# First mixture of experts: 23 units of 256 rows in place of 39 tiles of 128

## Chip, core and metric

One core of a Trainium2 chip runs the whole network as one program. The metric is the device time of one execution in microseconds, as the median of several runs. One profiled execution of the kernel before the change gives the trace. TensorE, VectorE, ScalarE and GpSimd are the engines; in the rows they are PE (its weight loads PEld), DVE, ACT and POOL, and SP is the engine that issues most of the loads and stores. A name with a q (DVEq) is the instruction queue of that engine.

## What is computed

The input is 4096 rows (8 x 512) of 128 fp32 values. Four blocks follow each other, each with a residual sum and a layer norm: a long convolution with gating, a top-1 mixture of experts, an attention-like block, and a top-2 mixture of experts with a capacity. The change is in the second block:

```python
logits = xf @ gate_w.T + gate_b
top1 = jnp.argmax(logits, axis=-1)
for e in range(8):
    h = jax.nn.relu(xf @ w1[e].T + b1[e])     # 128 -> 512
    y = h @ w2[e].T + b2[e]                   # 512 -> 128
    out = out + jnp.where((top1 == e)[:, None], y, 0)
```

## The kernel before

Each engine has a program of its own, in an order written by hand, and they meet at semaphores. The blocks lie one after the other in time, since each needs all rows of the one before.

*Routing.* At the end of the first block each row is sent by an indirect DMA of GpSimd to a slot of its expert in device memory (`x1_slots`, L1502). Each expert has its own area there. `plan2` on VectorE (L971 to L996) makes from the counts a table: for each of 39 tiles of 128 rows its expert and the place of its rows. 39 is what 4096 rows and 8 experts can need at most; tiles that are left over read a tile of padding rows, whose row number is out of bounds, so that nothing of them is written back. SP writes padding behind each expert's last row (L403).

*First experts (the stage of the change).* Tiles go two by two through 20 turns, the last with one tile; `blocks` unrolls the first and the last turns and loops over the others four at a time. In a turn, for the tiles u = 0 and 1:
- SP loads an expert-slot number from the table and then 128 rows into a ring of four (`rows_in2`, L391 and L392), one transfer for each tile.
- TensorE transposes the rows (L642), multiplies them with the four chunks of up weights (`up2`, L650), and later the hidden values with the down weights (`down2`, L658). Its order is: both `up2` of the next turn, `down2` of tile 0, transposes of the turn after next, `down2` of tile 1.
- ScalarE copies the transposed rows out (`got_rows`, L1298), does the ReLU (L1303) on what VectorE gave it, and copies the up weights of tile 1 to a fixed place (`weights2`, L1309).
- VectorE adds the up bias (`hidden2`, L1004), copies the up weights of tile 0 (L1014), copies the row numbers (L1027), and adds the down bias (L1030). The biases and the down weights are read in place, at an address computed from the expert's number, which each engine loads from the table (L268).
- GpSimd sends the results back to their rows by an indirect DMA for each tile (L1556, `scatter`), from a ring of two turns.

The hidden values (`hid`, `hidT`) and the transposed rows (`gotT`) have one place for each u. When all scatters have landed, SP reads the results back (`results2`, L418) and the third block begins.

*Second experts.* The last block has 40 turns of 256 rows, all units of known experts: rows in from two buffers (L433), merged (L1162), transposed (L773), copied out by ScalarE as 128x256 (L1416), multiplied up as four matmuls of 256 columns (L782), a Gelu on 128x512 twice (L1422), multiplied down (L791), scaled (L1176) and scattered (L1556). Transposed rows and hidden values have two places each, which alternate between turns. SP's read-back after it is L451.

Of the kernel before, what the change touches and what calls it, by code (L numbers as in the profile page):

```python
# [25 lines left out]
ds = bass.ds  # L26
# [24 lines left out]
TILES0 = N // P + E  # L51
SLOTS0 = N + P
NO_TILE = E * SLOTS0 // P
TURNS2 = TILES0 // 2
# [5 lines left out]

SCATTERED4 = (("scat4a", 0), ("scat4b", 0), ("scat4c", 0), ("scat2a", 16 * TILES0 // 2),
              ("scat2b", 16 * TILES0 // 2 - 16))
# [11 lines left out]
plan2 table2 st_pad back2 row2a row2b row2c row2d rows_t2 x2 w_in2a w_in2b up2 hid2 relu2 down2 y2 scat2a scat2b  # L74
# [15 lines left out]
def build(nc, t):  # L90
    with ExitStack() as ctx:
# [9 lines left out]
        x1_slots = nc.dram_tensor("x1_slots", ((NO_TILE + 1) * P, ROW), F32).ap()  # L101
# [11 lines left out]
        first_tile = sb("first_tile", [P, E])  # L113
        expert_no = sb("expert_no", [P, E])
        tile_no = sb("tile_no", [P, TILES0])
# [58 lines left out]
        def places(buffer, *shapes):  # L174
# [15 lines left out]
        w1, gotT = places(km_b1[:], [E * H], [2, P])  # L190
        w2, = places(prod[:], [E * HC, D])
        b1 = sb("b1", [P, E * HC])
        w1_now, = places(dft[:], [2, 2, H])
        b2, = places(acc[:], [E * D])
        plan_a, plan, y, wkv = places(
            kspec[:], [TILES0, E], [3, TILES0], [RING4, 2, D], [GB, D])
        hid, hidT = places(eo[:], [2, H], [2, HC, P])
# [3 lines left out]
        expert_of = sb("expert_of", [P, TILES0])  # L201
        experts_of = sb("experts_of", [P, TURNS2], I32)
        column_of = sb("column_of", [P, TILES0], I32)
# [39 lines left out]
        def blocks(engine, turns, size, turn):  # L243

            for q in range(size):
                turn(0, q, size)
            with engine.Fori(1, turns // size - 1) as i:
                for q in range(size):
                    turn(i, q, size)
            for q in range(size):  # L250
                turn(turns // size - 1, q, size - 1 - q)
# [9 lines left out]

        def tiles_in(j):

            return range(1 if isinstance(j, int) and j == TURNS2 - 1 else 2)

        def experts(engine, j):

            both = engine.value_load(experts_of[0:1, ds(j, 1)], min_val=0, max_val=E * E - 1)  # L268
            return both % E, both // E
# [71 lines left out]
        def _(sp):  # L341
# [57 lines left out]
            sp.dma_start(x1_slots[NO_TILE * P:, :], no_rows[:]).then_inc(s["st_pad"], 16)  # L399
            sp.wait_ge(s["plan2"], 2)  # L400
            for e in range(E):
                last = sp.value_load(tiles_i[0:1, 0, e:e + 1], min_val=P - 1, max_val=N + P - 1)
                sp.dma_start(x1_slots[ds(last + (e * SLOTS0 - P + 1), P), :], no_rows[:]).then_inc(s["st_pad"], 16)  # L403
# [8 lines left out]
            sp.wait_ge(s["scat2a"], 16 * TILES0 // 2)  # L412
            sp.wait_ge(s["scat2b"], 16 * TILES0 // 2 - 16)
# [49 lines left out]
        def _(pe):  # L463
# [172 lines left out]
            def row_transposes2(i, q, ahead):  # L636

                j, slot = i * 4 + q + ahead, (q + ahead) % 4
                pe.wait_ge(s["row2" + "abcd"[slot]], (i + (q + ahead) // 4 + 1) * 32)
                for u in range(2):  # L640
                    wait(pe, s["x2"], j * 2 + u - 1)
                    nc.tensor.transpose(bank[6 + u][:, 0:P], rows2[:, slot, u, 0:D], ident[:]) \  # L642
                        .then_inc(s["rows_t2"], 1)

            def up2(j, a, u):
# [1070 lines left out]
```

## Time and profile before

| | |
|---|---|
| Median of 3 runs | 709.55 us (708.76 to 710.51) |
| Profiled execution, its own time | 704.73 us |
| Span of the profile, first to last instruction | 702.9 us |
| Mean granted TensorE clock | 0.867 |
| TensorE busy | 517.0 us (74%) |
| VectorE, ScalarE, GpSimd busy | 330.0, 278.8, 344.5 us (47%, 40%, 49%) |

The profiled execution is one execution, so what is summed from its rows stands against its own 704.73 us, and 1.83 us of that lie outside the span. Busy time of TensorE is modelled at the ends of matmuls, which overlap in the pipeline. Idle time of an engine that bounds nothing costs nothing.

### The profile page before, as it was taken

What the parts mean: (1) busy time and instruction counts of PE and PEld (TensorE: products, weight loads), DVE (VectorE), ACT (ScalarE), POOL (GpSimd) and SP (SyncE); (2) the same over time, 40 slices, a digit from 0 to 9 for tenths busy, and PEclk for the clock granted to TensorE, in tenths of its full rate; (3) what the DMA queues carried; (4) which work ended last, traced back from release to release, by engine and by line L of the source; (5) the groups of instructions that cost most, each with busy time, mean ns of one, the idle gap of its engine ahead of it and who ended that gap; (6) DMA issues with size and microseconds to landing.
All of it is one profiled execution on the core that took longest, in us unless ns stands there. A gap on an engine that the chain in (4) does not pass through costs nothing.

```text
span 702.9 us, 10995 instructions
## 1 busy us (share of the span) xinstructions
PE 517.0 (74%) x2974; PEld 421.1 (60%) x2975; DVE 330.0 (47%) x1040; ACT 278.8 (40%) x683; POOL 344.5 (49%) x366
## 2 busy tenths in 40 slices
PE   4989998989968339888817677651079999999900
PEld 2735746648547238888815556441069999999800
DVE  2237286595575515545417576552023333333336
ACT  3333344343001114445426657841024444444407
POOL 2227254574643523443443247877714555555555
PEclk9999999999989659999969777955579999999955
DMA  8699900000132121211130001111134443344175
GB/s 319 227 307 341 358 1 1 23 8 30 32 119 72 48 69 47 62 51 46 44 99 22 0 13 44 39 51 51 54 100 134 124 133 124 119 120 134 40 212 157
DMA packets 62398, 69.83 MB, mean 99 GB/s; under 512 B 7520, under 2 KB 55402, under 8 KB 61458
## 3 DMA queue, kind: packets, MB, share of 16 engines
q1 hardware_dynamic: 55442, 56.57, 26.1%
q0 software_dynamic: 6912, 12.75, 5.5%
q8 instruction: 19, 0.31, 0.2%
q14 instruction: 25, 0.20, 0.1%
HBM read 38.85 MB, written 32.00 MB: 101 GB/s over the span
## 4 chain that ended last, share of the span: by engine, by line
PE 53%; issue 14%; DVE 11%; POOL 11%; ACT 5%; DMA 4%; SPq 1%; POOLq 0%; DVEq 0%; ACTq 0%
PE bank L782 10%; PE bank L791 10%; PE bank L650 6%; PE bank L516 5%; PE bank L658 5%; PE bank L497 4%; POOL second L1607 3%; PE bank L600 2%; PE bank L707 2%; POOL x_slots L1502 2%; DVE acc L826 2%; DVE prod L838 2%; ACT eo L1351 1%; POOL first L1607 1%; PE bank L773 1%
## 5 line engine op out<-in xcount | busy, mean ns | idle before, releaser
L1556 POOL DMA_INDIRECT back<-kspec,back x119 | 116.0, 975 | 147.9 <-DVE kspec L1030 57.3
L791 PE MATMUL bank<-spec,folded 128*128 128x128 f32 x640 | 83.9, 275 | 0.0
L791 PEld LDWEIGHTS bank<-spec,folded 128*128 128x128 f32 x640 | 80.6, 192 | 2.0
L782 PE MATMUL bank<-km_b,spec 128*128 128x256 f32 x320 | 78.0, 388 | 1.1 <-ACT km_b L1416 1.1
L1176 DVE TENSOR_SCALAR kspec<-bank,gated 128x128 f32<-128x128 f32 x80 | 28.1, 351 | 102.4 <-PE bank L791 102.4
L1422 ACT ACTIVATE folded<-bank 128x512 f32<-128x512 f32 x80 | 47.8, 597 | 62.6 <-PE bank L782 62.6
L516 PE MATMUL bank<-dft,spec 128*128 128x256 f32 x256 | 60.9, 390 | 10.6 <-POOL spec L1473 10.3
L782 PEld LDWEIGHTS bank<-km_b,spec 128*128 128x128 f32 x320 | 58.8, 194 | 8.5 <-issue 0.9
L497 PE MATMUL bank<-eo,dft 128*128 128x512 f32 x128 | 59.4, 610 | 2.8 <-DVE conv L850 2.1
L516 PEld LDWEIGHTS bank<-dft,spec 128*128 128x128 f32 x256 | 48.4, 195 | 20.4 <-POOL spec L1473 11.9
L838 DVE TENSOR_TENSOR prod<-bank,kspec 128x512 f32<-128x512 f32 x64 | 39.7, 682 | 31.3 <-PE bank L497 29.5
L650 PE MATMUL bank<-km_b,dft 128*128 128x128 f32 x312 | 46.2, 295 | 8.8 <-issue 8.5
L650 PEld LDWEIGHTS bank<-km_b,dft 128*128 128x128 f32 x312 | 39.9, 201 | 14.3 <-issue 12.8
L1004 DVE TENSOR_TENSOR eo<-bank,b 128x512 f32<-128x512 f32 x39 | 26.8, 691 | 45.6 <-PE bank L650 41.7
L826 DVE SCALAR_TENSOR_TENSOR acc<-bank,taps,acc 128x511 f32<-128x511 f32 (+2 forms) x48 | 35.8, 746 | 21.0 <-ACT acc L1228 19.9
L1480 POOL TENSOR_TENSOR gated<-conv,zs 128x512 f32<-128x512 f32 x16 | 20.4, 1274 | 48.2 <-DVE conv L850 48.2
L497 PEld LDWEIGHTS bank<-eo,dft 128*128 128x128 f32 x128 | 24.1, 195 | 30.4 <-issue 27.9
L1303 ACT ACTIVATE eo<-eo 128x512 f32<-128x512 f32 x39 | 24.5, 630 | 43.7 <-DVE eo L1004 22.7
L658 PE MATMUL bank<-prod,eo 128*128 x312 | 41.1, 275 | 0.0
L1162 DVE SCALAR_TENSOR_TENSOR gated<-xs,conv,gated 128x130 f32<-128x130 f32 x80 | 24.5, 348 | 32.3 <-DMA xs<-second 31.5
L773 PE MATMUL bank<-ident,gated 128*128 128x128 f32 x80 | 15.8, 281 | 31.3 <-DVE gated L1162 31.3
L658 PEld LDWEIGHTS bank<-prod,eo 128*128 128x128 f32 x312 | 37.9, 192 | 0.2 <-issue 0.2
(196 smaller groups left out, 970.4 us busy)
## 6 DMA issues: line engine op xcount, KB each, us to landing
second<-blank SPq DMA_DIRECT2D x1, 5280.0 KB, 22.8
first<-blank SPq DMA_DIRECT2D x1, 5280.0 KB, 38.1
gated<-first SPq DMA_DIRECT2D x40, 132.0 KB, 2.1
xs<-second SPq DMA_DIRECT2D x40, 132.0 KB, 2.2
back<-blank SPq DMA_DIRECT2D x1, 4096.0 KB, 33.6
zs<-back SPq DMA_DIRECT2D x6, 512.0 KB, 7.3
gated<-x_slots SPq DMA_DIRECT2D x40, 66.0 KB, 1.8
km_b<-in_kernel_dft SPq DMA_DIRECT2D x3, 768.0 KB, 9.4
```

What stands on the lines that cost most here:

```text
L497: ins = nc.tensor.matmul(bank[2 * (f % 2) + part][:], fm[:, kind, m, (f % 2) * P:(f % 2 + 1) * P], eo[:, (0 if even else 2) + m, :], start ...
L516: ins = nc.tensor.matmul(dst[:, 0:HL], spec[:, f, part, cols], im[:, f, part, :], start=(f == 0), stop=(f == FT - 1))
L650: ins = nc.tensor.matmul(bank[u][:, c * P:(c + 1) * P], w1_now[:, a, u, c * P:(c + 1) * P], gotT[:, u, :], start=True, stop=True)
L658: ins = nc.tensor.matmul(bank[4 + u][:, 0:D], hidT[:, u, c, :], w2[:, ds(e * HC + c, 1), :].rearrange("p a d -> p (a d)"), start=(c == 0), ...
L782: ins = nc.tensor.matmul(bank[4 * a + c // 2][:, (c % 2) * 2 * P:(c % 2 + 1) * 2 * P], fc[:, u, c * P:(c + 1) * P], pairT[:, a, :], start= ...
L791: ins = nc.tensor.matmul(bank[2 + k][:, 0:D], hid1[:, a, c, k * P:(k + 1) * P], proj[:, u, c, :], start=(c == 0), stop=(c == HC - 1))
L826: nc.vector.scalar_tensor_tensor(out=acc[:, a, back:], in0=bank[4][:, 0:L - back], scalar=taps[:, h, TAPS - 1 - back:TAPS - back], in1=acc ...
L838: ins = nc.vector.tensor_tensor(prod[:, f % 2, k, :].rearrange("p (b c) -> p b c", b=GB), src[:].rearrange("p (b c) -> p b c", b=GB), kspe ...
L1176: nc.vector.tensor_scalar(y[:, p % RING4, u, :], bank[2 + u][:, 0:D], rows4[:, p % RING4, u, D + 1:D + 2], None, ALU.mult).then_inc(s["y4" ...
L1422: nc.scalar.activation(hid1[:, u, 2 * c:2 * c + 2, :].rearrange("p c t -> p (c t)"), bank[4 * u + c][:], ACT.Gelu).then_inc(s["gelu4"], 1)
L1556: nc.gpsimd.indirect_dma_start(out=dst, out_offset=bass.IndirectOffsetOnAxis(ap=back[:, q, u:u + 1], axis=0), in_=y[:, buffer, u, :], in_o ...
L1607: nc.gpsimd.indirect_dma_start(out=(first3, second3)[k], out_offset=bass.IndirectOffsetOnAxis(ap=pos3[:, i % 2, k, m:m + 1], axis=0), in_= ...
```

## The change

A unit is now 256 rows (`W`) of one expert. There are 23 turns, one unit each (16 full ones and 7 for the rests of the experts). The place of the two tiles of a turn is taken by one transfer of 256 rows, two rows to a partition; two transposes into one bank and one copy of 128x256; four up matmuls with 256 columns; four biased ReLUs of 128x256 on ScalarE, straight out of the accumulators; and twice four down matmuls. Up weights, down weights and both biases of the unit's expert are copied by VectorE to fixed places, two of each, so that only VectorE and SP read the table. Hidden values and transposed rows alternate between two places. Padding behind an expert is 256 rows. The diff, cut to its core:

```diff
-TILES0 = N // P + E
+W = 2 * P
+TURNS2 = N // W + E - 1
...
     def rows_in2(i, q, ahead):
         j, slot = i * 4 + q + ahead, (q + ahead) % 4
-        wait(sp, s["rows_t2"], (j - 3) * 2)
+        wait(sp, s["rows_t2"], j - 3)
         wait(sp, s["back2"], j - 3)
-        for u in range(2):
-            column = sp.value_load(column_of[0:1, ds(j * 2 + u, 1)], min_val=0, max_val=NO_TILE)
-            sp.dma_start(rows2[:, slot, u, :], x1_slots[ds(column * P, P), :]) \
-                .then_inc(s["row2" + "abcd"[slot]], 16)
+        column = sp.value_load(column_of[0:1, ds(j, 1)], min_val=0, max_val=NO_PAIR)
+        sp.dma_start(rows2[:, slot], x1_slots[ds(column * W, W), :].rearrange("(p u) c -> p u c", u=2)) \
+            .then_inc(s["row2" + "abcd"[slot]], 16)
...
+    def up2(j, a):
+        pe.wait_ge(s["x2"], j + 1)
+        pe.wait_ge(s["w_up2"], j * 2 + 1)
         for c in range(HC):
-            ins = nc.tensor.matmul(bank[u][:, c * P:(c + 1) * P], w1_now[:, a, u, c * P:(c + 1) * P], gotT[:, u, :],
-                                   start=True, stop=True)
-        ins.then_inc(s["up2"], 1)
+            if c % 2 == 0:
+                wait(pe, s["relu2"], j * 2 - 3 + c // 2)
+            ins = nc.tensor.matmul(bank[4 * a + c // 2][:, (c % 2) * W:(c % 2 + 1) * W],
+                                   w1_now[:, a, c * P:(c + 1) * P], gotT[:, a, :], start=True, stop=True)
+            if c % 2 == 1:
+                ins.then_inc(s["up2"], 1)
...
+    def down2(j, a, k):
+        pe.wait_ge(s["relu2"], j * 2 + 2)
+        pe.wait_ge(s["w_down2"], j * 2 + 1)
+        wait(pe, s["y2"], j * 2 + k - 1)
         for c in range(HC):
-            ins = nc.tensor.matmul(bank[4 + u][:, 0:D], hidT[:, u, c, :],
-                                   w2[:, ds(e * HC + c, 1), :].rearrange("p a d -> p (a d)"),
-                                   start=(c == 0), stop=(c == HC - 1))
+            ins = nc.tensor.matmul(bank[2 + k][:, 0:D], hidT[:, a, c, k * P:(k + 1) * P],
+                                   w2_now[:, a, c, :], start=(c == 0), stop=(c == HC - 1))
...
     def turn2(i, q, left):   # TensorE
         j = i * 4 + q
         if left >= 1:
-            for u in tiles_in(j + 1):
-                up2(j + 1, (q + 1) % 2, u)
-        down2(j, 0, e[0])
+            up2(j + 1, (q + 1) % 2)
+        down2(j, q % 2, 0)
         if left >= 2:
             row_transposes2(i, q, 2)
-        for u in tiles_in(j)[1:]:
-            down2(j, u, e[u])
+        down2(j, q % 2, 1)
...
+    def up_weights2(j, a, e):   # VectorE
+        wait(v, s["up2"], j * 2 - 2)
+        nc.vector.tensor_copy(w1_now[:, a, :], w1[:, ds(e * H, H)]).then_inc(s["w_up2"], 1)
+        wait(v, s["relu2"], j * 2 - 2)
+        nc.vector.tensor_copy(b1_now[:, a, :], b1[:, ds(e * HC, HC)]).then_inc(s["w_up2"], 1)
+
+    def down_weights2(j, a, e):
+        wait(v, s["down2"], j * 2 - 2)
+        nc.vector.tensor_copy(w2_now[:, a], w2[:, ds(e * HC, HC), :]).then_inc(s["w_down2"], 1)
+        wait(v, s["y2"], j * 2 - 2)
+        nc.vector.tensor_copy(b2_now[:, a, :], b2[:, ds(e * D, D)]).then_inc(s["w_down2"], 1)

     def turn2(i, q, left):
         j, a, k = i * 4 + q, q % 2, i * 2 + q // 2
-        e = held[q] if q else experts(v, j)
-        if left >= 1:
-            held[q + 1] = experts(v, j + 1)
-            for u in tiles_in(j + 1):
-                hidden2(j + 1, u, held[q + 1][u])
         if left >= 2:
-            weights2(j + 2, a)
+            e = expert_at(j + 2)
+            up_weights2(j + 2, a, e)
         wait(v, s[("scat2a", "scat2b")[a]], k * 32)
-        v.wait_ge(s["row2" + "abcd"[q]], (i + 1) * 32)
+        v.wait_ge(s["row2" + "abcd"[q]], (i + 1) * 16)
         nc.vector.tensor_copy(back[:, q, :], ids2[:, q, :]).then_inc(s["back2"], 1)
-        for u in tiles_in(j):
+        v.wait_ge(s["w_down2"], j * 2 + 2)
+        for u in range(2):
             v.wait_ge(s["down2"], j * 2 + u + 1)
-            nc.vector.tensor_tensor(y[:, a, u, :], bank[4 + u][:, 0:D], b2[:, ds(e[u] * D, D)], ALU.add) \
+            nc.vector.tensor_tensor(y[:, a, u, :], bank[2 + u][:, 0:D], b2_now[:, a, :], ALU.add) \
                 .then_inc(s["y2"], 1)
+        if left >= 2:
+            down_weights2(j + 2, a, e)
...
     def relu2(j, u):   # ScalarE
+        wait(a, s["down2"], j * 2 - 2)
+        a.wait_ge(s["w_up2"], j * 2 + 2)
+        for c in range(HC):
+            if c % 2 == 0:
+                a.wait_ge(s["up2"], j * 2 + c // 2 + 1)
+            ins = nc.scalar.activation(hidT[:, u, c, :], bank[4 * u + c // 2][:, (c % 2) * W:(c % 2 + 1) * W],
+                                       ACT.Relu, bias=b1_now[:, u, c:c + 1])
+            if c % 2 == 1:
+                ins.then_inc(s["relu2"], 1)

     def turn2(i, q, left):
         j = i * 4 + q
         if left >= 1:
-            relu2(j + 1, 0)
+            relu2(j + 1, (q + 1) % 2)
         if left >= 2:
-            for u in range(2):
-                got_rows(j + 2, u)
-        if left >= 1 and len(tiles_in(j + 1)) > 1:
-            relu2(j + 1, 1)
-        if left >= 2:
-            weights2(j + 2, q % 2)
+            pair_rows2(j + 2, q % 2)

+    pair_rows2(0, 0)
+    relu2(0, 0)
+    pair_rows2(1, 1)
     blocks(a, TURNS2, 4, turn2)
```

## Rows read from the trace of the kernel before

**Rows 1.** Windows: engine busy times, granted clock, DMA share, GB/s.

```profile
264.00:347.00 83.00, 74.46 (x605) 69.80 (x604) 42.12 (x108) 38.77 (x89) 33.26 (x34) 1.00 0.19 51
515.00:660.00 145.00, 144.48 (x984) 135.36 (x984) 46.33 (x150) 63.83 (x154) 71.51 (x74) 0.99 0.40 119
```

**Rows 2.** Timeline, first experts, one turn: start, duration, engine, line.

```profile
303.79 1.13 PE L650 MATMUL bank<-km_b,dft 128*128 128x128 f32 x8
303.94 0.63 ACT L1303 ACTIVATE eo<-eo 128x512 f32<-128x512 f32 x1 [0.22 <-PE bank L658]
304.80 0.62 ACT L1309 COPY dft<-km_b 128x512 f32 x1 [0.23 <-issue]
...
305.51 1.13 PE L650 MATMUL bank<-km_b,dft 128*128 128x128 f32 x8 [0.59 <-issue]
```

**Rows 3.** Timeline, first experts, start and end.

```profile
253.36 8.13 SPq L392 DMA_DIRECT2D gated<-x_slots  x8
256.42 0.66 PE L642 MATMUL bank<-ident,gated 128*128 128x128 f32 x2 [16.32 <-DMA gated<-x_slots]
...
261.57 2.70 PE L650 MATMUL bank<-km_b,dft 128*128 128x128 f32 x16
...
346.29 1.14 PE L650 MATMUL bank<-km_b,dft 128*128 128x128 f32 x8
...
354.34 13.17 SPq L418 DMA_DIRECT2D xT<-back  x4
```

**Rows 4.** Timeline, second experts, one turn.

```profile
582.97 1.89 PE L782 MATMUL bank<-km_b,spec 128*128 128x256 f32 x8
584.03 0.60 ACT L1422 ACTIVATE folded<-bank 128x512 f32<-128x512 f32 x1 [1.22 <-PE bank L782]
...
584.90 0.60 ACT L1422 ACTIVATE folded<-bank 128x512 f32<-128x512 f32 x1 [0.27 <-PE bank L782]
...
586.08 0.37 ACT L1416 COPY km_b<-bank 128x256 f32<-128x256 f32 x1 [0.59 <-PE bank L773]
...
586.59 1.60 PEld L782 LDWEIGHTS bank<-km_b,spec 128*128 128x128 f32 x8
586.70 1.89 PE L782 MATMUL bank<-km_b,spec 128*128 128x256 f32 x8
```

**Rows 5.** The page's DMA issues: count, KB each, median us to landing.

```profile
gated<-first SPq DMA_DIRECT2D x40, 132.0 KB, 2.1
...
gated<-x_slots SPq DMA_DIRECT2D x40, 66.0 KB, 1.8
```

**Rows 6.** Timeline, second experts, start and end.

```profile
513.39 0.69 PE L773 MATMUL bank<-ident,gated 128*128 128x128 f32 x2 [31.29 <-DVE gated L1162]
...
519.34 1.99 PE L782 MATMUL bank<-km_b,spec 128*128 128x256 f32 x8 [0.52 <-ACT km_b L1416]
...
663.33 3.73 PE L791 MATMUL bank<-spec,folded 128*128 128x128 f32 x32
...
671.86 8.14 SPq L451 DMA_DIRECT2D zs<-back  x8
```

**Rows 7.** TensorE's semaphore instructions: ns min/median/max, starts.

```profile
L87 PEldq EVENT_SEMAPHORE  x259: 51/51/5791, 20.1 to 665.7; - x130
```

**Rows 8.** Groups of ScalarE by shape: total us, mean ns.

```profile
L1416 ACT COPY km_b<-bank 128x256 f32<-128x256 f32 x40 | 14.9, 372 | 52.7 <-PE bank L773 52.7
...
L1228 ACT ACTIVATE acc<-bank,tap_bias,taps 128x512 f32<-128x512 f32 x16 | 12.4, 776 | 29.6 <-PE bank L469 29.6
```

**Rows 9.** VectorE beside GpSimd, timeline; two lines' durations.

```profile
245.06 0.96 POOL L1502 DMA_INDIRECT x_slots<-res_rows,pos  x1 [0.30 <-issue]
...
246.18 0.43 DVE L1014 COPY dft<-km_b 128x512 f32 x1 [1.19 <-issue]
246.33 1.11 POOL L1502 DMA_INDIRECT x_slots<-res_rows,pos  x1 [0.30 <-issue]
...
301.55 1.29 DVE L1004 TENSOR_TENSOR eo<-bank,b 128x512 f32<-128x512 f32 x2 [1.98 <-issue]
...
L1014 DVE COPY dft<-km_b x20: 426/427/429, 246.2 to 345.4; 128x512 f32 x20
...
L1030 DVE TENSOR_TENSOR kspec<-bank,acc x39: 282/291/293, 265.7 to 350.9; 128x128 f32<-128x128 f32 x39
```

More of the change, by code:

```diff
@@ L243, in blocks @@
         def blocks(engine, turns, size, turn):
+            whole = (turns - 1) // size
+            rest = turns - whole * size
             for q in range(size):
                 turn(0, q, size)
-            with engine.Fori(1, turns // size - 1) as i:
+            with engine.Fori(1, whole) as i:
                 for q in range(size):
                     turn(i, q, size)
-            for q in range(size):
-                turn(turns // size - 1, q, size - 1 - q)
+            for q in range(rest):
+                turn(whole, q, rest - 1 - q)
         def pipeline3(*stages):
@@ L260, in pipeline3 @@
                         stage(i + ahead)
[L262 to L269, printed above, removed]
         def each(engine, count, body):
@@ L645, in up2 @@
[L645 to L656 removed]
+                    ins = nc.tensor.transpose(bank[6 + a][:, u * P:(u + 1) * P], rows2[:, slot, u, 0:D], ident[:])
@@ L989, in _ @@
+            then(nc.vector.tensor_tensor(plan_a[:], plan_a[:], per_pair(tiles[:, 1, :]), ALU.mult), "plan2")
             then(nc.vector.reduce_sum(plan[:, 1, :], plan_a[:], X), "plan2")
-            then(nc.vector.scalar_tensor_tensor(out=plan[:, 2, :], in0=plan[:, 1, :], scalar=float(NO_TILE),
-                                                in1=tile_no[:], op0=ALU.add, op1=ALU.add), "plan2")
-            nc.vector.tensor_scalar(column_of[:], plan[:, 2, :], float(NO_TILE), None, ALU.min) \
+            then(nc.vector.scalar_tensor_tensor(out=plan[:, 2, :], in0=plan[:, 1, :], scalar=float(NO_PAIR),
+                                                in1=pair_no[:], op0=ALU.add, op1=ALU.add), "plan2")
@@ L993, in _ @@
+            nc.vector.tensor_scalar(column_of[:], plan[:, 2, :], float(NO_PAIR), None, ALU.min) \
                 .then_inc(s["table2"], 1)
-            pairs = expert_of[:].rearrange("p (j u) -> p j u", u=2)
-            nc.vector.scalar_tensor_tensor(out=experts_of[:], in0=pairs[:, :, 1], scalar=float(E), in1=pairs[:, :, 0],
-                                           op0=ALU.mult, op1=ALU.add).then_inc(s["table2"], 1)
+            nc.vector.tensor_scalar(expert_of[:], plan[:, 0, :], float(E - 1), None, ALU.min) \
+                .then_inc(s["table2"], 1)
@@ L1009, in _, with expert_at @@
-            held = {}
-            def weights2(j, a):
-                e = experts(v, j)[0]
-                wait(v, s["up2"], (j - 2) * 2 + 1)
-                nc.vector.tensor_copy(w1_now[:, a, 0, :], w1[:, ds(e * H, H)]).then_inc(s["w_in2a"], 1)
+            def expert_at(j):
+                return v.value_load(expert_of[0:1, ds(j, 1)], min_val=0, max_val=E - 1)
+            def up_weights2(j, a, e):
[3 more added lines that the diff above has]
+                nc.vector.tensor_copy(b1_now[:, a, :], b1[:, ds(e * HC, HC)]).then_inc(s["w_up2"], 1)
@@ L1035, in _ @@
-            first = experts(v, 0)
-            for u in range(2):
-                hidden2(0, u, first[u])
+                e = expert_at(j)
+                up_weights2(j, j, e)
+                down_weights2(j, j, e)
             blocks(v, TURNS2, 4, turn2)
@@ L1552, in scatter @@
                 g.wait_ge(s["back" + tag], j + 1)
-                for u in tiles_in(j) if tag == "2" else range(2):
+                for u in range(2):
                     g.wait_ge(s["y" + tag], j * 2 + u + 1)
```

121 lines of the change are left out of this document (43 added, 78 removed).

## The prediction

> **What bounds the kernel now.** The windows come first, since the change touches one stage only [rows 1]. From 264 to 347 us, the first experts' steady stretch, TensorE is busy 74.46 of 83.00 us at full granted clock (1.00, the 2.4 GHz level) while VectorE is busy 42, ScalarE 39 and GpSimd 33: TensorE is the nearest to a bound, but a tenth of its time is missing. The second experts' stretch shows the same machine without that hole: 144.48 of 145.00 us busy. So the reader should see two experts' stages of one design, one that leaks and one that doesn't.
>
> The timeline of one turn shows the leak [rows 2]. Up-projections of the turn's two tiles begin at 303.79 and 305.51, and TensorE waits 0.59 us before the second. ScalarE holds it: it can start its second ReLU (303.94) only when the down-projection of the same place is done, since the place is not doubled, and only behind that ReLU comes its weight copy, 304.80 to 305.42; the matmul follows 0.09 us later. A turn of two tiles therefore lasts (346.29 - 261.57) / 18 = 4.71 us [rows 3]. The stage runs from its first row load at 253.36 to the read-back of its results at 354.34 us, 100.98 us [rows 3], and nothing else bridges it, so its length goes into the time one to one.
>
> **The change, part by part.** What replaces the turn is, operation for operation, the turn of the second experts: four matmuls of 256 columns up, eight of 128 down, two transposes, double places for hidden values and weights. That stage is in this trace and is my price list. Its turn starts at 582.97 and again at 586.70: 3.73 us [rows 4]; over its matmuls from 519.34 on, with loop boundaries, I take 3.74. So a turn is 0.97 us shorter, but there are 23 of them instead of 19.5: the units have fixed number, and 23 x 256 = 5888 rows go through TensorE instead of 39 x 128 = 4992. Steady work: 23 x 3.74 = 86.0 against 19.5 x 4.71 = 91.8, about 5.8 us to gain before ends.
>
> *The ends, by the second stage's own.* Start: scatter landing and the padding loads ahead of the first row load I leave where they are (nine padding transfers grow from 66 to 132 KB; a 132 KB load lands in 2.1 us, a 66 KB one in 1.8 [rows 5], and the pads end before the last scatter lands; cost 0, at most 0.4). Rows of turn 0 then come in one transfer: 253.36 + 2.1 + 0.1 = 255.6 for the first transpose, instead of 256.42. From first transpose to the second up-projection the second stage takes 519.34 - 513.39 = 5.95 us [rows 6]. Here ScalarE does two ReLUs after the last half of the first up-projection in place of one Gelu, about 0.83 instead of 0.60, and the copy of the next rows is queued behind them: 0.25 more. Second up-projection at 255.6 + 5.95 + 0.25 = 261.8.
>
> From there the second stage's 40 turns need 667.06 - 519.34 = 147.72 us (the last matmul of [rows 6] starts a group at 663.33 that lasts 3.73). Seventeen turns fewer: 147.72 - 17 x 3.74 = 84.1. TensorE ends at 345.9. The tail from the last matmul to the read-back is 671.86 - 667.06 = 4.80 there (two down-projections, four scatters queued on GpSimd, landing) and the same code here: 350.7. The old stage's end is 354.34, so 3.6 us.
>
> *Waits that are new.* TensorE gets one more semaphore to pass ahead of an up-projection and one ahead of a down-projection, 51 ns of its sequencer each [rows 7]. In the second stage the copied rows end at 586.45 and the weight load follows at 586.59 without a hole [rows 4], so nearly nothing is spare: 0 to 0.05 us a turn, I take 0.02, rounded up 0.5 in 22 turns. TensorE's own expert loads and computed weight addresses go; they show no idle of their own, so 0.
>
> *Clock.* In the old start TensorE ran at the 1.2 GHz level until into its second up-projection (the 16 instructions from 261.57 take longer than the 1.13 of later ones); in the second stage, the same pattern of work at its start, the second up-projection at 519.34 is already fast (1.99 for 8) [rows 3, 6]. I use the second, but if the clock rises only after that group the 1.72 us of it doubles. Cost 0 to 1.7, I take 0.4.
>
> *ScalarE.* Per turn it loses two ReLUs of 512, two copies of 128 and a weight copy of 512, and gains one copy of 128x256 (0.372) and four biased ReLUs of 128x256. These the trace does not show. Below, the same shape without bias: 0.372; a bias and a scale pointer together turn 0.60 for 128x512 [rows 4] into 0.776, so above, 0.372 + 0.18 = 0.55 [rows 8]. With one pointer of the two, I take 0.46. The first pair can start 1.06 us after the up-projection begins, the second at 1.93 [rows 4], so they end at 1.93 + 0.92 = 2.85; the transposed rows, for which ScalarE must then be free, come at 3.11 (586.08 - 582.97). Hidden with 0.26 to spare, and at 0.55 still about on time if consecutive ones overlap; if none does, the chain is 1.06 + 4 x 0.55 + 0.37 + 0.25 = 3.88 a turn, 0.14 over.
>
> *VectorE.* It loses two bias adds of 128x512, keeps one copy of up weights and gains copies of the down weights and of both biases. A weight copy is 0.427 [rows 9]; y adds are 0.29 [rows 9], and that I take for the three small copies too: 2 x 0.43 + 5 x 0.29 = 2.31. Expert loads: it stood 1.98 us for issue at a loop's start, with two loads and the jump in it [rows 9]; one load is half, 1.0. Sum 3.3 of 3.74. What is queued matters more: the up weights of the unit after next are copied first in a turn, before anything that waits for a scatter, and are wanted when TensorE's next turn begins. Behind the last y add, 0.4 into a turn of TensorE, stand two copies (0.43, 0.29), the load (1.0) and the up weights (0.43): done at 2.55 of 3.74, 1.2 us of cover, and the jump, one turn in four, eats up to 1.0. Taken as nothing; without that cover every us late is one us of TensorE. The shorter plan (23 columns for 40) lies before the last scatter's landing: nothing.
>
> *GpSimd and SP.* 46 scatters instead of 39, two a turn, 0.96 + 0.30 each [rows 9], 2.5 of 3.74; a scatter of the ring of two has over a turn to land before its place is wanted. SP issues one load a turn instead of two. Nothing.
>
> Sum: 3.6 - 0.5 - 0.4 = 2.7 us less. The profiled execution, 704.73, becomes 702.0; it lies 4.82 under the median of the runs, so I carry the difference, 709.55 - 2.7 = 706.9.
>
> **Rivals.** *VectorE and GpSimd lock each other, slower.* Three SBUF copies a turn now run while scatters are being issued, where before there was one. The trace has that collision: the copy at 246.18 was under way when the scatter at 246.33 was issued, and that scatter took 1.11 instead of 0.96, while the copies are 0.426 to 0.429 in all 20 cases [rows 9]. So by the row the scatter pays 0.15, the copy nothing, and GpSimd's 2.5 a turn has room for it. The case is there if a copy has to wait out a scatter: 3.3 + 0.97 = 4.27 a turn, 22 x 0.53 = 11.7 lost, 9 net, 718.5; it decides from a VectorE turn of 3.74 + 2.7 / 22 = 3.86. Against it: the copies' constant time; for it: only this one overlap is on record. The Trainium skill (SBUF — State Buffer, in "SBUF: two separate sides") states the rule behind this: an fp32 copy within SBUF on VectorE locks GpSimd out of the port they share, and descriptors of GpSimd's own DMAs wait. By that rule the scatters are late and not the copies, which is what the one row shows; two scatters a turn each held for a whole copy would be 2 x (0.96 + 0.30 + 0.43) = 3.4, still under the turn.
>
> *ScalarE binds.* Every ReLU at 0.55 without overlap gives 3.88 a turn, 22 x 0.14 = 3.1: 710.0, no change. At the full 0.776 of the 512-wide row the turn would be 4.8 and the time near 730; the size speaks against it.
>
> *The turn is as forecast and the ends eat it.* Clock late (1.7), waits at 0.05 (1.1), pads 0.4: 3.6 - 3.2 = 0.4 gained, 709.1; halfway, 708.3. The old start speaks for it, the second stage's start against.
>
> *More is gained*: no wait costs, clock early, 705.5.
>
> **Chances.** About 0.3%, 2.1 us, is what a measurement of this kernel can tell from no change. Forecast (704.9 to 707.4): 0.52. More gained, counted as faster: 0.08. Ends eat it: 0.17, ScalarE at its upper bound: 0.06, both same. VectorE and GpSimd, or ScalarE well over its bound: 0.17, slower. Sum: faster 0.60, same 0.23, slower 0.17. The range takes in the ends cases and the weaker half of the slower ones (a turn up to about 3.98, 5 us lost): 704.6 to 712.0.
>
> **What would show it.** Right: a TensorE turn of 3.73 to 3.76 with no idle ahead of the up-projections; 22 turns from about 262 to 346; the last scatter landing near 351; VectorE's weight copies over before the up-projection that wants them. The biased ReLU's row gives its price directly. Wrong: TensorE idle released by the rows' copy (ScalarE binds), by the weight copies (VectorE binds), copies longer than 0.43 beside scatters (the lock), or a granted clock at the lower level inside the steady stretch.

## The result, and the profile after

| | before | after |
|---|---|---|
| Median on one chip, 20 runs each | 708.19 us (702.15 to 712.24) | 703.96 us (700.51 to 706.64) |
| Ratio, 95% interval | | 0.9944 (0.9921 to 0.9967) |
| Profiled execution: own time, span | 704.73, 702.9 us | 701.64, 699.8 us |
| First experts, first row load to read-back | 100.98 us | 99.79 us |

The ratio is 4.0 us less, 2.3 to 5.6 by its interval (the medians differ by 4.2). The forecast was 2.7 us less and 706.9 us; 703.96 lies 0.6 us under the range. On this chip the kernel before had a median of 708.19 instead of the 709.55 of its first three runs.

The page of after: the biased ReLU, whose price no row of before had (total us, mean ns, idle before), and the row loads.

```profile
L1298 ACT ACTIVATE eo<-bank,dft 128x256 f32<-128x256 f32 x92 | 38.3, 471 | 35.9 <-PE bank L647 35.5
...
gated<-x_slots SPq DMA_DIRECT2D x23, 132.0 KB, 2.1
```

Windows of after: the stage, and its steady part. Against [rows 1], TensorE has no hole left: 77.22 of 77.22 us.

```profile
253.00:355.00 102.00, 91.77 (x598) 84.83 (x598) 35.96 (x154) 48.08 (x116) 46.54 (x51) 0.94 0.20 56
265.38:342.60 77.22, 77.22 (x528) 72.78 (x527) 33.69 (x144) 40.96 (x101) 40.48 (x41) 1.00 0.21 60
```

Timeline of after, the stage's start (answers to [rows 3]). The second up-projection (259.86) lasts 3.68, and the third starts 5.52 behind it, where a turn is 3.73. TensorE was granted its lower clock until into that second up-projection: 0.50 from 259.8 to 262.0, and 1.00 from 263.4 on.

```profile
251.54 20.69 SPq L383 DMA_DIRECT2D gated<-x_slots  x7
...
253.77 0.66 PE L638 MATMUL bank<-ident,gated 128*128 128x128 f32 x2 [16.05 <-DMA gated<-x_slots]
...
254.89 3.78 PE L647 MATMUL bank<-km_b,dft 128*128 128x256 f32 x8 [0.46 <-ACT km_b L1290]
...
259.86 3.68 PE L647 MATMUL bank<-km_b,dft 128*128 128x256 f32 x8 [0.76 <-ACT km_b L1290]
...
265.38 1.89 PE L647 MATMUL bank<-km_b,dft 128*128 128x256 f32 x8
...
269.12 1.89 PE L647 MATMUL bank<-km_b,dft 128*128 128x256 f32 x8
```

One looped turn (answers to [rows 2, 4]). Three readings: the turn is 307.05 - 303.24 = 3.81, while the written-out one above is 269.12 - 265.38 = 3.74; scatters issued at 303.49 and 304.78 last 0.98 although VectorE copies start 0.16 and 0.04 us behind them, and the copies last 0.42 and 0.43; the rows are in place (306.43 + 0.37 = 306.80) before TensorE wants them.

```profile
302.62 0.37 ACT L1290 COPY km_b<-bank 128x256 f32<-128x256 f32 x1 [0.35 <-PE bank L638]
...
303.21 1.59 PEld L647 LDWEIGHTS bank<-km_b,dft 128*128 128x128 f32 x8
303.24 1.97 PE L647 MATMUL bank<-km_b,dft 128*128 128x256 f32 x8
...
303.49 0.98 POOL L1537 DMA_INDIRECT back<-kspec,back  x1 [1.55 <-DVE kspec L1021]
303.65 0.42 DVE L1006 COPY dft<-prod 128x512 f32 x1
...
304.38 1.70 ACT L1298 ACTIVATE eo<-bank,dft 128x256 f32<-128x256 f32 x4 [1.39 <-PE bank L647]
304.78 0.98 POOL L1537 DMA_INDIRECT back<-kspec,back  x1 [0.30 <-issue]
304.82 0.43 DVE L999 COPY dft<-km_b 128x512 f32 x1 [0.62 <-PE bank L647]
...
306.43 0.37 ACT L1290 COPY km_b<-bank 128x256 f32<-128x256 f32 x1 [0.35 <-PE bank L638]
...
307.05 1.99 PE L647 MATMUL bank<-km_b,dft 128*128 128x256 f32 x8
```

The end: the last matmul ends at 346.76, the read-back starts at 351.33, a tail of 4.57.

```profile
343.03 3.73 PE L657 MATMUL bank<-dft,eo 128*128 128x128 f32 x32
...
349.20 0.98 POOL L1537 DMA_INDIRECT back<-kspec,back  x1 [0.30 <-issue]
...
351.33 4.58 SPq L414 DMA_DIRECT2D xT<-back  x2
```

So the stage gives 1.2 us of the 3.1 between the two profiled executions. Another 1.8 is the front, 251.5 instead of 253.4 us long, whose code is the same in both; from the read-back on, both need 348.5 us.

### The profile page after: what moved, and what is told of

It reads as the page before. It is cut to its first block, busy times and chain, and to the rows that moved or that the text cites. A ratio compares the mean times of both kernels' runs of the same rounds, so it can differ in the third digit from the quotient of the medians.

```text
span 699.8 us, 10463 instructions
## 1 busy us (share of the span) xinstructions
PE 524.5 (75%) x2908; PEld 427.2 (61%) x2908; DVE 320.6 (46%) x1082; ACT 282.1 (40%) x698; POOL 352.0 (50%) x373
## 4 chain that ended last, share of the span: by engine, by line
PE 54%; POOL 13%; issue 13%; DVE 10%; DMA 4%; ACT 3%; SPq 1%; POOLq 0%; DVEq 0%; ACTq 0%
PE bank L776 10%; PE bank L785 10%; PE bank L647 6%; PE bank L512 6%; PE bank L657 6%; POOL second L1588 4%; PE bank L493 4%; PE bank L596 2%; POOL x_slots L1483 2%; PE bank L465 2%; POOL first L1588 2%; DVE acc L820 2%; PE bank L701 2%; DVE prod L832 2%; PE bank L468 1%
## 5 line engine op out<-in xcount | busy, mean ns | idle before, releaser
L1537 POOL DMA_INDIRECT back<-kspec,back x126 | 123.2, 978 | 139.9 <-DVE kspec L1021 48.9
L493 PE MATMUL bank<-eo,dft 128*128 128x512 f32 x128 | 57.8, 595 | 2.8 <-DVE conv L844 2.1
L1298 ACT ACTIVATE eo<-bank,dft 128x256 f32<-128x256 f32 x92 | 38.3, 471 | 35.9 <-PE bank L647 35.5
L647 PE MATMUL bank<-km_b,dft 128*128 128x256 f32 x184 | 48.5, 410 | 1.2 <-ACT km_b L1290 1.2
L657 PE MATMUL bank<-dft,eo 128*128 128x128 f32 x368 | 48.1, 275 | 0.0
L657 PEld LDWEIGHTS bank<-dft,eo 128*128 128x128 f32 x368 | 46.3, 192 | 1.2
L647 PEld LDWEIGHTS bank<-km_b,dft 128*128 128x128 f32 x184 | 35.3, 202 | 6.5 <-ACT km_b L1290 2.0
L1588 POOL DMA_INDIRECT first<-dft,pos x32 | 31.2, 974 | 12.4 <-issue 9.8
```

What stands on the lines that cost most here:

```text
L493: ins = nc.tensor.matmul(bank[2 * (f % 2) + part][:], fm[:, kind, m, (f % 2) * P:(f % 2 + 1) * P], eo[:, (0 if even else 2) + m, :], start ...
L647: ins = nc.tensor.matmul(bank[4 * a + c // 2][:, (c % 2) * W:(c % 2 + 1) * W], w1_now[:, a, c * P:(c + 1) * P], gotT[:, a, :], start=True, ...
L657: ins = nc.tensor.matmul(bank[2 + k][:, 0:D], hidT[:, a, c, k * P:(k + 1) * P], w2_now[:, a, c, :], start=(c == 0), stop=(c == HC - 1))
L1298: ins = nc.scalar.activation(hidT[:, u, c, :], bank[4 * u + c // 2][:, (c % 2) * W:(c % 2 + 1) * W], ACT.Relu, bias=b1_now[:, u, c:c + 1])
L1537: nc.gpsimd.indirect_dma_start(out=dst, out_offset=bass.IndirectOffsetOnAxis(ap=back[:, q, u:u + 1], axis=0), in_=y[:, buffer, u, :], in_o ...
L1588: nc.gpsimd.indirect_dma_start(out=(first3, second3)[k], out_offset=bass.IndirectOffsetOnAxis(ap=pos3[:, i % 2, k, m:m + 1], axis=0), in_= ...
```

## The experiments

Each row of the table is one profiled execution, cut at three transfers: the first row load, the read-back, and the first load of the second experts. "Third block" is what lies between the two stages of experts. Only the stages' lengths are compared, since the front varies by 5 us with the same code.

| kernel | median | ratio (95%) to before on the same chip | first experts | third block | second experts |
|---|---|---|---|---|---|
| before | | | 101.0 | 155.6 | 161.9 |
| before, again | 708.08 | 0.999 (0.9957 to 1.0024) | 100.7 | 160.3 | 164.2 |
| before, one more profile | (710.69) | | 100.8 | 160.3 | 164.1 |
| after | 703.96 | 0.9944 (0.9921 to 0.9967) | 99.8 | 155.6 | 161.9 |
| after, again | 704.05 | 0.9916 (0.9882 to 0.995) | 97.6 | 155.6 | 162.0 |
| after, one more profile | (702.15) | | 100.0 | 155.6 | 161.9 |
| after, waits first | 703.96 | 0.9908 (0.9871 to 0.9944) | 96.9 | 158.8 | 161.9 |
| after, warm start | 703.55 | 0.9937 (0.9905 to 0.997) | 97.6 | 155.6 | 161.9 |
| after, 27 units | 723.0 | 1.0201 (1.0143 to 1.0259) | 115.4 | 157.2 | 162.0 |
| before, early copy | 691.09 | 0.9723 (0.9689 to 0.9758) | 89.2 | 156.0 | 161.9 |
| early copy, written out | 693.79 | 0.9772 (0.9725 to 0.9819) | 88.4 | 156.9 | 161.9 |
| before, warm third block | 703.89 | 0.9911 (0.9877 to 0.9944) | 100.9 | 154.6 | 161.9 |
| after, warm third block | 705.21 | 0.994 (0.991 to 0.9969) | 100.1 | 155.8 | 161.9 |
| early copy, warm third block | 691.06 | 0.9746 (0.9703 to 0.9789) | 89.1 | 153.9 | 161.8 |
| before, 12 transposes | 710.0 | 1.0013 (0.9989 to 1.0038) | 100.7 | 160.3 | 164.2 |
| before, 24 transposes | 707.71 | 1.0002 (0.9981 to 1.0022) | 100.5 | 158.8 | 161.9 |
| after, 12 transposes | 704.75 | 0.9942 (0.9921 to 0.9962) | 99.9 | 155.7 | 162.2 |
| after, 24 transposes | 704.36 | 0.9948 (0.9921 to 0.9975) | 97.5 | 157.1 | 164.2 |

**Both kernels once more**, without an edit.

> The kernel before, unchanged, against itself: ratio 1.000. Two theories of where the 4 us of the medians come from, when the two profiles show the stage itself only 1.2 us shorter (100.98 to 99.79 us from first row load to read-back) and its start 1.8 us earlier. Theory A: all of it is the stage; the front of the network is the same in both kernels, its end differs by some us from execution to execution, and so does the moment at which the granted clock rises at the stage's start. Then the first row load of this profile can lie anywhere from about 251 to 255 us, with the stage at 100 to 103 us. Theory B: the changed kernel has a faster front; then this profile starts its row loads near 253.4 again.

> The changed kernel once more. Theory A (the gain is the stage): ratio 0.993 to 0.998; a stage of 97.5 to 100 us, the short end if the clock is up before the second up-projection (1.9 instead of 3.7 us for its eight instructions); the start of its row loads scattered like the old kernel's. Theory B (a faster front): the row loads start near 251.5 again and the stage is again within 0.3 of 99.8.

The changed kernel's stage was 97.6 us this time, because the clock rose earlier; its timeline:

```profile
259.12 3.17 PE L647 MATMUL bank<-km_b,dft 128*128 128x256 f32 x8 [0.46 <-ACT km_b L1290]
...
263.48 1.99 PE L647 MATMUL bank<-km_b,dft 128*128 128x256 f32 x8 [0.97 <-ACT km_b L1290]
```

The second up-projection is fast (1.99), as [rows 6] had it: what the late clock costs there is 5.52 - 3.83 = 1.7 us, the whole of the upper bound, and it comes in some executions and not in others. Its ratio, 0.9916, lies under the 0.993 to 0.998 expected if the gain is all the stage's, though its interval reaches 0.995. The kernel before showed something larger that no step of the forecast knows: third block and second experts took 324.5 us, where its first profile had 317.5.

**Is the 0.08 of a looped turn the order of the waits?** The rows' arrival, which comes last, is waited for last; the other waits of the up-projection are passed before it.

```diff
-                pe.wait_ge(s["x2"], j + 1)
+                wait(pe, s["relu2"], j * 2 - 2)
                 pe.wait_ge(s["w_up2"], j * 2 + 1)
+                pe.wait_ge(s["x2"], j + 1)
                 for c in range(HC):
-                    if c % 2 == 0:
-                        wait(pe, s["relu2"], j * 2 - 3 + c // 2)
```

> In the changed kernel TensorE passes the waits that are over long ago (weights, accumulator bank) ahead of the wait for the rows, instead of behind it. If the 3.81 us of a looped turn against 3.73 of an unrolled one come from waits handled after the last arrival: looped turns 3.73 to 3.76, the 16 of them 0.8 to 1.3 us shorter together, ratio to the kernel before 0.002 below that of the changed kernel. If the loop's own register arithmetic costs it whatever the order, or the rows arrive late: 3.81 again, no change.

Yes: in the same looped stretch the turn is now 306.89 - 303.15 = 3.74, and the stage 96.9 us. Timeline of this kernel:

```profile
302.54 0.37 ACT L1289 COPY km_b<-bank 128x256 f32<-128x256 f32 x1 [0.34 <-PE bank L638]
303.05 1.60 PEld L646 LDWEIGHTS bank<-km_b,dft 128*128 128x128 f32 x8
303.15 1.89 PE L646 MATMUL bank<-km_b,dft 128*128 128x256 f32 x8
...
306.89 1.89 PE L646 MATMUL bank<-km_b,dft 128*128 128x256 f32 x8
```

The edit also joins two waits for accumulator banks into one. The rows show that this isn't what helped: the eight weight loads take 1.60 here and 1.59 in the changed kernel, so nothing was lost in their middle. What became shorter is the way from the end of the rows' copy to the first weight load: 302.54 + 0.37 = 302.91 to 303.05 here, 0.14 us, against 302.62 + 0.37 = 302.99 to 303.21, 0.22. The stage's 96.9 is 0.7 less than the 97.6 above. The median stayed, so over executions this gain isn't seen; this profile's third block was 3 us longer.

**Was the leak of the old kernel only ScalarE's order?** In the kernel before, ScalarE's weight copy goes ahead of its second ReLU; nothing else is changed.

```diff
-                if left >= 1 and len(tiles_in(j + 1)) > 1:
-                    relu2(j + 1, 1)
                 if left >= 2:
                     weights2(j + 2, q % 2)
+                if left >= 1 and len(tiles_in(j + 1)) > 1:
+                    relu2(j + 1, 1)
```

> The kernel before, with ScalarE's weight copy moved ahead of its second ReLU, which waits for the down-projection. If that order makes TensorE's wait of 0.5 to 0.6 us in each old turn: the wait is gone, the turn goes from 4.71 to about 4.1 to 4.2 us, 19 turns gain 10 to 12 us, ratio about 0.985. If VectorE (two bias adds, two table loads a turn) or the ReLU behind it is the next bound right away: a turn of 4.5 to 4.7 and a ratio of 0.994 to 1.000. If the leak has another cause: 1.000.

Yes, and this version beats both kernels, the one before by 18 and the changed one by 13 us. The 10 to 12 us that were expected are in the stage, which went from 100.7 (the profile of before, again, on the same chip) to 89.2; of the 18 us, the other 6.6 between these two profiles lie behind the stage (324.5 against 317.9), in code that is the same. Its turn of two tiles is 304.54 - 300.51 = 4.03 instead of 4.71, and the wait of 0.59 [rows 2] is gone: ScalarE copies (300.59) before its ReLU (301.11), and both tiles' 16 matmuls run as one group.

```profile
300.51 2.02 PE L650 MATMUL bank<-km_b,dft 128*128 128x128 f32 x16
300.59 0.62 ACT L1309 COPY dft<-km_b 128x512 f32 x1 [0.15 <-issue]
...
301.11 0.63 ACT L1303 ACTIVATE eo<-eo 128x512 f32<-128x512 f32 x1
...
304.54 2.02 PE L650 MATMUL bank<-km_b,dft 128*128 128x128 f32 x16
```

By these rows the changed kernel buys a turn shorter by 4.03 - 3.81 = 0.22 us and pays 3.5 turns more; so all that it gained in the stage was the old order's leak. It was tried next whether VectorE's loop boundaries, which cost this version some 0.2 us each, can go: its 20 turns written out.

```diff
-            blocks(v, TURNS2, 4, turn2)
+            for j in range(TURNS2):
+                turn2(j // 4, j % 4, min(4, TURNS2 - 1 - j))
```

> The kernel before with ScalarE's weight copy ahead of its second ReLU, and VectorE's 20 turns written out instead of looped over, so that an expert's number is loaded once and no jump is taken. If VectorE's reload and jump make the hole of about 1.9 us that is left in every fourth turn: four holes gone, 691.1 to 684 or 686. If the hole is TensorE's own loop or the loads' order: 690 to 691.

A miss. The boundaries' holes went, but the turn stayed (305.05 - 301.01 = 4.04) and the stage was only 0.8 us shorter; the time was no better than that of early copy. What holds the turn at 4.03 is TensorE itself, which is busy 54.91 of 55.00 us.

```profile
285.00:340.00 55.00, 54.91 (x467) 53.14 (x468) 32.27 (x83) 29.30 (x69) 27.37 (x28) 1.00 0.21 59
```

**What is a unit worth?** Four units more, which hold only padding.

```diff
-TURNS2 = N // W + E - 1
+TURNS2 = N // W + E + 3
```

> The changed kernel with 27 turns in place of 23: the four more read padding rows and write nothing back. If a turn costs what TensorE's looped turn shows, 3.81 us, whatever it holds: 15.2 us more, about 719 us, ratio 1.015. If padding units are cheaper (their scatters drop every row): less than 12.

The stage took 115.4 us. In this profile its start ran at the lower clock (second up-projection 3.78), so the changed kernel's profiles with such a start, 99.8 to 100.1 us, stand against it: (115.4 - 100.0) / 4 = 3.85 us a unit, as expected of a looped turn. That the stage is bound by the number of units stands. The median, 723.0, is 4 us above the 719 expected; the stage's 15.4 us don't explain that, and this profile's third block was 1.6 us longer.

**Can the start's clock be raised?** 36 transposes of the identity, whose result nobody reads, in TensorE's idle time ahead of the first rows; and one more profile each of the kernels without them.

```diff
+            for _ in range(36):
+                nc.tensor.transpose(bank[0][:, 0:P], ident[:], ident[:])
             row_transposes2(0, 0, 0)
```

> The changed kernel with 36 extra transposes of the unit matrix into an unused accumulator bank, in TensorE's idle time ahead of the first rows; they change no result. If the lower granted clock at the stage's start is what makes it 97.6 or 99.8 us: the first up-projection takes 1.9 instead of 3.2 to 3.8 us, the second 1.9 in every execution, the stage about 95.5 to 96 us, 2 to 4 us below the changed kernel, ratio to the kernel before 0.987 to 0.990. If the clock has no part in it: as the changed kernel, 0.992 to 0.994.

> A third profile of the kernel before, to part the time by sections: front (to the first row load), first experts (to the read-back), third block (to the first load of the second experts), rest. So far: front 253.4 and 251.7, experts 101.0 and 100.7, third block 155.6 and 160.3, rest 193. Theory A (the stage gains 2 to 3 us, what the medians show beyond that is the third block's and the front's own spread): experts 100.5 to 101.5, the third block again somewhere in 155 to 161. Theory B (the old stage is at times longer): experts above 102 here.

> A third profile of the changed kernel, by the same sections: so far front 251.5 and 255.8, experts 99.8 and 97.6, third block 155.7 and 155.6. Theory A: experts 97.5 to 100, third block anywhere in 155 to 161. Theory C (the change makes the third block short, since TensorE comes to it otherwise): 155.6 a third time.

A miss: the stage took 97.6, not 95.5 to 96 us. The transposes were over at 252.4, and TensorE was then idle for 4.83 us until the rows came. The granted clock was still 1.00 through that idle time and the first two transposes of rows (0.44 us, where the changed kernel took 0.66), but it was at 0.50 when the first up-projection ran. The second was fast, as it also is in some executions without the transposes. Timeline, then windows with the granted clock as the seventh number, after the five engines:

```profile
257.23 0.44 PE L638 MATMUL bank<-ident,gated 128*128 128x128 f32 x2 [4.83 <-DMA gated<-x_slots]
...
258.13 3.46 PE L647 MATMUL bank<-km_b,dft 128*128 128x256 f32 x8 [0.46 <-ACT km_b L1292]
...
262.78 2.00 PE L647 MATMUL bank<-km_b,dft 128*128 128x256 f32 x8 [0.97 <-ACT km_b L1292]
```

```profile
252.40:257.20 4.80, 0.01 (x1) 0.00 (x0) 0.00 (x0) 0.00 (x0) 0.39 (x1) 1.00 0.24 70
257.20:257.70 0.50, 0.44 (x2) 0.20 (x2) 0.00 (x0) 0.00 (x0) 0.00 (x0) 1.00 0.83 213
258.10:260.90 2.80, 2.77 (x7) 2.23 (x8) 0.00 (x0) 0.60 (x2) 0.00 (x0) 0.50 0.38 102
```

**Where the rest of the lead lies.** The two profiles gave the same third blocks as the runs above: 160.3 for the kernel before, 155.6 for the changed one, in code that is the same. Windows from the read-back on (a granted clock of 1.00 is the higher level). First the kernel before in its first profile, then once more.

```profile
354.30:384.30 30.00, 15.45 (x73) 11.94 (x74) 14.94 (x73) 16.08 (x61) 10.23 (x10) 0.72 0.24 71
384.30:414.30 30.00, 22.10 (x112) 16.83 (x112) 21.07 (x97) 19.64 (x66) 10.19 (x9) 0.77 0.00 1
414.30:444.30 30.00, 20.32 (x109) 16.18 (x110) 22.16 (x93) 20.89 (x69) 23.61 (x25) 0.77 0.11 37
```

```profile
352.40:382.40 30.00, 16.49 (x61) 12.37 (x62) 12.00 (x58) 14.97 (x58) 10.07 (x9) 0.62 0.24 71
382.40:412.40 30.00, 22.09 (x119) 17.62 (x118) 22.12 (x101) 18.18 (x65) 7.46 (x6) 0.75 0.00 0
412.40:442.40 30.00, 21.32 (x106) 16.48 (x106) 19.80 (x87) 19.21 (x65) 23.28 (x23) 0.72 0.11 37
```

The long third block has 0.62, 0.75 and 0.72 where the short one has 0.72, 0.77 and 0.77, as the changed kernel has in its first profile. That it is the same work at less clock, and not a wait, shows in the block's first matmuls, first of the kernel before in its first profile, then once more:

```profile
367.53 5.94 PE L707 MATMUL bank<-kt,lnT 128*128 128x384 f32 x16
...
376.90 1.92 PE L722 MATMUL bank<-v_sb,zs 128*128 128x1 f32 x16 [2.12 <-DVE v_sb L1063]
```

```profile
365.58 7.46 PE L707 MATMUL bank<-kt,lnT 128*128 128x384 f32 x16
...
376.45 3.32 PE L722 MATMUL bank<-v_sb,zs 128*128 128x1 f32 x16 [2.11 <-DVE v_sb L1063]
```

The same 16 matmuls take 7.46 instead of 5.94 us, and the other 16 take 3.32 instead of 1.92. In the long block the granted clock was 0.50 for the first group's first 3.9 us (365.7 to 369.5); in the short one it was 0.70 on average over the group's first 2.0 us (367.7 to 369.5). These two groups are 2.9 of the 4.7 us. Over 88 executions of the kernel before the mean granted clock of a whole run goes from 0.853 to 0.871 and tells its time: the 11 runs under 0.858 have a median of 712.5 us, the 7 from 0.867 on 705.3 (a line through all falls by 0.52 us for each 0.001; correlation -0.79). For the 20 of the changed kernel the line falls by 0.15. The mean over a whole run doesn't tell the two kernels apart: it is 0.861 over the 88 and over the 20.

The test is to hold the clock up there: 108 transposes of the identity between the last down-projection and the third block, in either kernel and in the version with the early copy. Nobody reads their results.

```diff
+            for _ in range(108):
+                nc.tensor.transpose(bank[3][:, 0:P], ident[:], ident[:])
+
             def transposes(dst, src, done):
```

> The kernel before with 108 extra transposes of the unit matrix on TensorE between its last down-projection and the third block, in time it would idle; they change no result. So far the third block is 155.7 us once and 160.3 twice in the old kernel, with another pattern of the granted clock, and 155.6 in four of four profiles of the changed one (one of them with the warm start); the second experts then take 161.9 or 164.2. If that clock pattern is what the medians show beyond the stage: with the clock up at its start the third block is 150 to 155 us here, the long pattern is gone, the median falls by 4 to 8 us, ratio 0.989 to 0.994. If the long third block has another cause (transfers, GpSimd): the extra transposes change nothing, ratio 1.000.

> The same 108 transposes in the changed kernel. If the clock pattern is the cause: the third block as short as in the old kernel with them, and the changed kernel's lead over that one shrinks to the stage's own 1 to 3 us (ratio of the two 0.996 to 0.9985). If not: the lead stays 4 to 5 us.

> The kernel before with ScalarE's weight copy ahead of its second ReLU, and the 108 transposes. By the stages: 691.1 less what the third block gains, 686 to 690 us. If the third block is at its best there already (156.0 in its profile): 691.

The kernel before gained 5.0 us without a change to its experts: 703.89, where the changed kernel with the same transposes needs 705.21 on the same chip. Its ratio, 0.9911, is that of the changed kernel (0.9944 and 0.9916), which itself gained nothing from the transposes (0.994), nor did early copy. Of the changed kernel's lead nothing is left to see, less than the 1 to 3 us of the stage that were expected (ratio of the two 1.002 instead of 0.996 to 0.9985); in the profiles, its stage is 0.8 us shorter and its third block 1.2 us longer. The window of the kernel before with its 108 transposes has the clock at 0.94 in the first 30 us:

```profile
355.10:385.10 30.00, 24.36 (x159) 20.51 (x158) 16.02 (x80) 16.14 (x62) 11.44 (x11) 0.94 0.24 71
```

Why they bring the old third block to 154.6 and leave the changed one at 155.8 can be read in the two timelines, first the kernel before, then the changed one:

```profile
365.89 0.66 PE L691 MATMUL bank<-ident,zs 128*128 128x128 f32 x4 [1.74 <-ACT zs L327]
367.43 0.66 PE L691 MATMUL bank<-ident,zs 128*128 128x128 f32 x4 [0.89 <-ACT zs L327]
367.93 5.41 PE L710 MATMUL bank<-kt,lnT 128*128 128x384 f32 x16
```

```profile
364.70 0.66 PE L685 MATMUL bank<-ident,zs 128*128 128x128 f32 x4 [2.43 <-ACT zs L319]
366.24 1.12 PE L685 MATMUL bank<-ident,zs 128*128 128x128 f32 x4 [0.88 <-ACT zs L319]
367.15 6.32 PE L704 MATMUL bank<-kt,lnT 128*128 128x384 f32 x16
```

In the changed kernel the extra transposes end 2.43 us ahead of the block's first work instead of 1.74, and by the second group the clock has fallen (1.12 instead of 0.66). Its 16 matmuls then take 6.32 us, about what they took without the extra transposes (6.22), and in the kernel before 5.41.

**Is it the moment at which TensorE falls quiet?** If the pattern of the clock hung on the moment at which the stage's last matmul ends, 12 or 24 of the same transposes in that place, 1.3 or 2.7 us of work, would move either kernel into the other's pattern.

> The kernel before with 12 of the extra transposes behind its last down-projection: TensorE falls quiet 1.3 us later than before, far too early to keep the clock up for the third block. If the third block's pattern hangs on the moment at which TensorE falls quiet: its length is another one than the old kernel's usual 160.3, and so is the median (704 to 706 instead of 708.5), or it is the long one in all executions (710 to 712). If it is chance from execution to execution, the same for every kernel: median 708 to 709, spread 704 to 714.

> The same with 24 transposes, quiet 2.7 us later. The moment decides: again another length of the third block than with 12, somewhere in 154 to 161. Chance: 708 to 709.

> The changed kernel with 12 extra transposes behind its last down-projection. The moment decides: the third block leaves its 155.6, which it had in four of four profiles, and the median its 704.0; 706 to 711 if it falls into the long pattern. Chance: 704 with a spread as before.

> The changed kernel with 24. The moment decides: another length of the third block than with none or with 12, between 154 and 161, and the median with it. Chance: 704.

Not supported: the medians stayed, 710.0 and 707.7 for the one, 704.8 and 704.4 for the other. Single profiles did move (158.8 for the one with 24, and 157.1 with second experts of 164.2 for the other), and the changed kernel with its waits first and with 27 units had 158.8 and 157.2, so both kernels have more than one pattern, and one profile doesn't tell how often each occurs. What puts the kernel before into the long one more often stays open.

## Why the prediction missed, point by point

- **The leak and the new turn: right.** TensorE has no idle ahead of an up-projection behind the stage's start and binds every turn, in written-out code at 3.74 us as summed from the second experts; 23 of them fill the stage. The stage, forecast at 98.3 us, was 97.5 to 100.1 in six profiles of the changed kernel whose experts' code was as changed.
- **Extra semaphores: too small.** Taken at 0.02 a turn, bound at 0.05. Looped turns took 3.80 to 3.83, 0.08 more, together about 1.2 us instead of 0.5. The experiment with the waits first shows what did it: waits that had long been fulfilled stood behind the last one.
- **Clock at the start: mis-sized, in steps where a value between was taken.** The third up-projection starts 3.83 us behind the second or 5.50 to 5.83, by execution: 0 or 1.7 to 2.0 us, where 0.4 was taken. With the early clock the first up-projection is shorter too (3.17 instead of 3.78 us), so stages with an early and a late clock are 2.2 to 2.6 us apart (97.5 to 97.6 against 99.8 to 100.1).
- **ScalarE: right.** The biased ReLU took 0.471 (taken 0.46, bounds 0.372 and 0.55), and consecutive ones overlap, four in 1.62 to 1.70. It binds nowhere behind the stage's start, where the first two up-projections wait 0.46 and 0.76 us for its copies of the rows.
- **VectorE and GpSimd: the rival fell.** Copies of 128x512 beside scatters took 0.42 to 0.44; the stage's 46 scatters had a median of 0.979 and a maximum of 1.08. Three scatters were issued while such a copy was under way, and took 1.04, 1.07 and 1.08, as at 270.71 below; where the copy started behind the scatter, as at 303.49, it took 0.98 in most cases (one of 1.05 had no such copy under way). The Trainium skill (SBUF — State Buffer, "SBUF: two separate sides") states that such a copy locks GpSimd out of the shared port, so that it can't write the descriptors of its DMAs. The trace agrees in the direction, at 0.06 to 0.10 us a scatter, which nothing waited for. VectorE was busy 33.69 of 77.22 us, about 1.6 a turn; 3.3 had been summed. The three small copies were priced too high (0.16 to 0.22 instead of 0.29); the 1.0 for an expert's number isn't counted in busy time, so its share stays open.

```profile
270.52 0.43 DVE L999 COPY dft<-km_b 128x512 f32 x1 [0.44 <-PE bank L647]
270.71 1.08 POOL L1537 DMA_INDIRECT back<-kspec,back  x1 [0.30 <-issue]
```

- **The tail: 4.57**, forecast 4.80.
- **The step that failed: "nothing else bridges it, so its length goes into the time one to one", with the 4.82 us between the profiled execution and the median carried as a constant.** Against the profiled execution the sum was close, but by luck: 702.0 forecast, 701.64 measured, of whose 3.1 us less the stage gave 1.2 and the front, whose code is the same, 1.8. But that execution of the kernel before was one with a short third block. Its other two profiles were 7 us longer there (324.4 and 324.5 against 317.5), and its 88 runs go with the clock; the changed kernel's three profiles all have the short one, and its first lies 2.3 us under its median, not 4.8. The part of the lead that isn't in the stage comes from what the clock does behind it: there the same matmuls take 7.46 or 5.94 us, and the kernel before with the clock held up is as fast as the changed one. How much of the 4.0 us comes from each can't be told from single profiles. By the stages' profiles, 100.5 to 101.0 against 97.5 to 100.1, it is 0.4 to 3.5 us for the experts. Why the change makes the short pattern more frequent wasn't shown.
- **The base.** 709.55 was a median of three, 1.4 us above that of 20. With the gain 1.5 us too small (2.7 against 4.2 between the medians), that makes the 2.9 us of error.
- **The range.** The stage's terms at their best give 709.55 - 3.6 = 705.95; the prediction's 705.5 for more gained and its lower end, 704.6, have no term for the rest. The range held nothing for the base or for the length of unchanged stages, at which the runs shown (708.76 to 710.51, with a profile at 704.73) already hinted.

## What to carry to other kernels

When a profiled execution lies several microseconds off the median, that gap is an unknown of its own: look for it stage by stage in the granted clock, and let the range take it in. Before a leaking stage is replaced, look for the queue order that makes it leak: here two lines exchanged on ScalarE gave 18 us, some 11.5 of them in the stage, where a new stage with wider units but 18% more rows gave 4. And pass the waits that are fulfilled early ahead of the one that comes last: here that took 0.08 us off each looped turn, though no median shows it.

## What the runs showed that was not expected

- The same instructions of the third block and the second experts took 317.5 to 324.5 us in profiles of the two kernels, which don't differ there, and the rows differ by the granted clock: one group of 16 matmuls took 5.94 or 7.46 us.
- Waits that are passed only behind the last arrival cost TensorE 0.08 us a turn in looped code and nothing that shows in written-out code (3.81 against 3.74).
- Work done ahead of a stage didn't keep the clock up for its first matmuls: behind 36 transposes the granted clock stayed at 1.00 through 4.83 us of idle time and two short transposes, and was at 0.50 for most of the next eight matmuls, which took 3.46 us, against 2.00 later.
